# A macaron block with slot attention: the attention output projection in another PSUM bank, and the second FFN two rounds sooner

**Profiler page.** The page is one execution under the profiler, slowest core; times in us unless marked ns, Lnnn a source line. Parts: engine busy times, 40 slices in busy tenths (PEclk is TensorE's granted clock), DMA queues, the critical chain, the costliest instruction groups (busy, mean ns, idle before and its releaser), DMA issues. The chain is left out here.

```text
span 3060.7 us, 102828 instructions
## 1 busy us (share of the span) xinstructions
PE 2930.8 (96%) x34624; PEld 2555.0 (83%) x34624; DVE 2675.9 (87%) x4371; ACT 1844.9 (60%) x5448; POOL 2050.0 (67%) x3191
## 2 busy tenths in 40 slices
PE   5999999999999999789999999999899999999999
PEld 4888888888888888678888888888688888888888
DVE  7999999999999998378888888888799999999998
ACT  2777777777777777777777777777222222222222
POOL 5788888888888887366666666666655555555553
PEclk9999999999999999899999999999899999999999
DMA  4455555555555555456666666665333333333332
GB/s 107 113 139 137 137 137 137 137 137 137 137 137 137 137 137 140 152 147 171 176 171 174 173 172 175 172 174 150 88 79 76 75 76 77 75 76 77 75 76 58
DMA packets 814248, 387.11 MB, mean 126 GB/s; under 512 B 586068, under 2 KB 748244, under 8 KB 814168
## 3 DMA queue, kind: packets, MB, share of 16 engines
q1 hardware_dynamic: 814168, 386.07, 49.0%
HBM read 184.49 MB, written 134.22 MB: 104 GB/s over the span
## 5 line engine op out<-in xcount | busy, mean ns | idle before, releaser
L767 PE MATMUL banks<-ffn_xT_hl,w_hl 128*128 128x128 f16 x12288 | 729.3, 219 | 0.0
L499 PE MATMUL banks<-w_hl,midT_hl 128*128 128x256 f16 x6144 | 712.8, 273 | 6.4 <-DVE low_hl L687 5.8
L767 PEld LDWEIGHTS banks<-ffn_xT_hl,w_hl 128*128 128x128 f16 x12288 | 703.9, 98 | 3.9 <-issue 0.6
L499 PEld LDWEIGHTS banks<-w_hl,midT_hl 128*128 128x128 f16 x6144 | 595.5, 98 | 75.9 <-DVE midT_hl L681 7.8
L660 DVE TENSOR_TENSOR_SCAN runmax<-restart,banks 128x1024 f32<-128x1024 f32 x256 | 585.5, 2287 | 8.1 <-PE banks L747 0.2
L599 ACT ACTIVATE midT_hl<-banks 128x1024 f16<-128x1024 f32 x256 | 261.7, 1022 | 291.8 <-PE banks L779 291.4
L681 DVE SCALAR_TENSOR_TENSOR midT_hl<-banks,midT_hl 128x1024 f16<-128x1024 f32 x256 | 312.0, 1219 | 90.1 <-ACT midT_hl L599 89.9
L298 POOL TENSOR_TENSOR ffn_xT_hl<-ffn_xT,ffn_xT_hl 128x256 f16<-128x256 f32 x256 | 189.5, 740 | 281.4 <-ACT ffn_xT_hl L293 278.9
L665 DVE TENSOR_TENSOR step<-runmax 128x1024 bf16<-128x1024 f32 x256 | 338.6, 1323 | 8.9
L499 PE MATMUL banks<-wqkfv_hl,att_xT_hl 128*128 128x512 f16 (+1 forms) x1536 | 294.8, 329 | 2.0 <-issue 1.4
L577 POOL TENSOR_TENSOR x_res<-x_res,half_b 128x256 f32<-128x256 f32 x256 | 269.1, 1051 | 17.5 <-DMA x_res<-x 17.3
(11 more groups left out here) (142 smaller groups left out, 6824.5 us busy)
## 6 DMA issues: line engine op xcount, KB each, us to landing
projected<-qkvf_out SPq DMA_DIRECT2D x128, 384.0 KB, 2.4
ffn_xT<-ffn_blocks SPq DMA_DIRECT2D x1024, 32.0 KB, 2.0
gates_d<-gates_out SPq DMA_DIRECT2D x128, 256.0 KB, 2.8
gates<-gates_d SPq DMA_DIRECT2D x128, 256.0 KB, 3.7
qkv<-projected SPq DMA_DIRECT2D x128, 256.0 KB, 2.8
x_in<-in_L_attn_x SPq DMA_DIRECT2D x128, 128.0 KB, 2.6
x_res<-in_L_attn_x SPq DMA_DIRECT2D x128, 128.0 KB, 2.3
x<-x_out SPq DMA_DIRECT2D x128, 128.0 KB, 2.2
```

The source lines that it names most:

```text
L499: last = nc.tensor.matmul(dst, left(lp, k), right(rp, k), start=(k == 0 and lp == rp), stop=(k == blocks - 1 and lp == 1))
L767: nc.tensor.matmul(mid_ps[t.slot][:, cols], w1_hl[:, wp, k, cols], xT_hl[:, t.ring, xp, k], start=(c % PER_BANK == 0 and k == 0 and wp == xp),
```

**Starting point.**

- median of 3 runs: 3061.09 us (3058.4 to 3061.35)
- the profiled execution: its time, and its span: 3062.39 us, 3060.7 us
- PE busy: 2930.8 us (96%)
- DVE busy: 2675.9 us (87%)
- POOL busy: 2050.0 us (67%)
- ACT busy: 1844.9 us (60%)
- 0 to 1110 us: first FFN and the projections of attention
- about 1110 to 2172 us: the rest of those, and attention
- 2172 to 3060.7 us: second FFN

**Task.**

```python
x = x + 0.5 * ffn(layernorm(x)); x = x + attention(layernorm(x)); x = x + 0.5 * ffn(layernorm(x))

# ffn: 16 groups of 64 columns; in each group only the column with the largest mask logit is kept
mask_logits = einsum('bl,lxy->bxy', x @ m1, m2) + mb
mid = relu((x @ w1)[argmax column of each group]);  res = mid @ w2[those rows] + b2

# attention: 4 heads of 64, 64 slots, sequences of 512 tokens (4 tiles); s = 1 - exp(f)
q, k = silu(x @ Wq), silu(x @ Wk);  v = x @ Wv;  f = log_sigmoid(x @ Wf) / 8
hk = hk * exp(f) + outer(k, s);  p = softmax(q * scale @ hk)
hv = hv * exp(f) + outer(s, v);  o = p @ hv          # step by step over the sequence
return (o * rsqrt(mean(o * o) + eps) * g_norm_w) @ Wo
```

**Change tried.** The output projection of attention is written to the upper half of bank 6 (beside the transposed Pt) instead of bank 7 (beside o), except in the last four tiles, and the waits of read_out, project_out and transpose_Pt follow that. VectorE's order in an attention round is changed: make_St comes before decay_Hk, and turn_o comes last. decay_Hv multiplies whole 128 x 128 blocks with the mask own_head in place of the two 64-row diagonal parts. The second FFN begins two rounds sooner, and the sums of its first two rows are made in bank 0.

```diff
@@ -507,7 +507,7 @@
                     prepare(eng)
             return stage
 
-        def ffn_phase(src, dst, base, starts_at, low_ps, res_ps, projected=None):
+        def ffn_phase(src, dst, base, starts_at, low_ps, res_bank, first_res_bank=None, projected=None):
 
             src_t = src.rearrange("(t p) d -> t p d", p=P)
             dst_t = dst.rearrange("(t p) d -> t p d", p=P)
@@ -520,6 +520,15 @@
 
             def is_first(t):
                 return isinstance(t.n, int) and t.row == 0
+
+
+            FIRST = 0 if in_first else 2
+
+            def in_first_bank(t, lag=0):
+                return isinstance(t.n, int) and 0 <= t.row - lag < FIRST
+
+            def res_ps(t):
+                return first_res_bank if in_first_bank(t) else res_bank
 
             def on_sync(sp):
                 def load_residual(t):
@@ -694,7 +703,7 @@
                     if in_first:
                         after(dve, norm2.centred, t, lag=2)
                     nc.vector.scalar_tensor_tensor(x_out[:, t.slot],
-                                                   res_ps, FFN_SCALE,
+                                                   res_ps(t), FFN_SCALE,
                                                    x_res[:, t.slot], ALU.mult, ALU.add).then_inc(out_made, 1)
 
                 def blocks_of_x1(t):
@@ -758,6 +767,7 @@
                         pe.wait_ge(S["logit_made"], tiles)
                         pe.wait_ge(S["decay_col_made"], tiles // CHUNKS * (CHUNKS - 1))
                         pe.wait_ge(S["PtT_made"], tiles)
+                        pe.wait_ge(S["att_res_added"], tiles - LAST)
                     after(pe, mid_low_made, t, lag=2)
 
                     for c in range(KF):
@@ -791,7 +801,7 @@
                     after(pe, norm.low_made, t)
                     after(pe, low_low_made, t, lag=1)
                     after(pe, low_h1_made, t, lag=1)
-                    if in_first:
+                    if in_first or in_first_bank(t, lag=4):
                         after(pe, out_made, t, lag=4)
                     three(low_ps, lambda p, k: m1_hl[:, p, k], lambda p, k: xT_hl[:, t.ring, p, k],
                           KD).then_inc(low_done, 1)
@@ -800,15 +810,15 @@
                     if is_first(t) and in_first:
                         pe.wait_ge(highs_made, 4)
                         pe.wait_ge(lows_made, 4)
-                    elif is_first(t):
+                    elif isinstance(t.n, int) and t.row == FIRST and not in_first:
                         pe.wait_ge(S["o_raw_made"], tiles)
                         pe.wait_ge(S["att_res_added"], tiles)
                     after(pe, mid_low_made, t)
                     after(pe, out_made, t, lag=1)
-                    if in_first:
+                    if in_first or in_first_bank(t):
                         after(pe, low_h1_made, t, lag=-3)
                         after(pe, low_low_made, t, lag=-3)
-                    three(res_ps,
+                    three(res_ps(t),
                           lambda p, k: midT_hl[:, t.slot, p, k], lambda p, k: w2_hl[:, p, k],
                           KF).then_inc(res_done, 1)
 
@@ -852,7 +862,7 @@
             bank_G, bank_T, bank_state, bank_pair = bank(0), bank(1), bank(2), bank(3, 2)
             bank_logits, bank_PtT, bank_o = bank(5), bank(6), bank(7)
             L_ps, col_ps = bank_logits[:, 0:D], bank_logits[:, D:D + PAIRS]
-            o_ps, out_ps = bank_o[:, 0:D], bank_o[:, D:2 * D]
+            o_ps = bank_o[:, 0:D]
             PtT_ps = bank_PtT[:, 0:D]
             G_ps, decay_ps = bank_G[:, 0:D], bank_G[:, D:2 * D]
 
@@ -923,6 +933,10 @@
                     lag += 1
                 after_chunk(eng, sem, t, counted, lag)
 
+            def out_ps(t):
+
+                return (bank_o if isinstance(t.n, int) and t.n >= tiles - LAST else bank_PtT)[:, D:2 * D]
+
             def on_sync(sp):
                 def load_gates(t):
                     after(sp, S["St_made"], t, lag=4)
@@ -1162,19 +1176,15 @@
                                                 ).then_inc(S["Hk_made"], 1)
 
                 def decay_Hv(t):
-                    if isinstance(t.n, int) and t.n == 0:
-
-                        nc.vector.memset(state[:, :, 1], 0.0)
+
                     if t.chunk:
                         after_chunk(dve, S["decay_col_made"], t, LATER)
                         after_chunk(dve, S["state_sum_made"], t, EARLIER, lag=1)
                         after(dve, S["o_done"], t, lag=2)
-                        for z in range(2):
-                            own = slice(z * HD, (z + 1) * HD)
-                            last = nc.vector.tensor_tensor(
-                                state[own, t.slot, 1, :, own], state_sum[own, 1, :, own],
-                                decay_col[own, t.ring].rearrange("p (a c) -> p a c", c=1).broadcast_to([HD, PAIRS, HD]),
-                                ALU.mult)
+                        for a in range(PAIRS):
+                            last = nc.vector.scalar_tensor_tensor(
+                                state[:, t.slot, 1, a], state_sum[:, 1, a], decay_col[:, t.ring, a:a + 1],
+                                own_head[:, :], ALU.mult, ALU.mult)
                         last.then_inc(S["Hv_made"], 1)
 
                 def divide_o(t):
@@ -1196,13 +1206,13 @@
                     after_dma(dve, res_loaded, t)
                     after_dma(dve, att_stored, t, lag=2)
 
-                    nc.vector.scalar_tensor_tensor(x_out[:, t.slot], out_ps, HD ** 0.5 / S_ATT,
+                    nc.vector.scalar_tensor_tensor(x_out[:, t.slot], out_ps(t), HD ** 0.5 / S_ATT,
                                                    x_res[:, t.slot], ALU.mult, ALU.add
                                                    ).then_inc(S["att_res_added"], 1)
 
                 return Phase([(divide_o, -2), (decay_Hv, 0), (k_low, 1), (scale_logits, 0),
-                               (mask_AB, 1, 2), (finish, -5), (add_states, 0), (decay_Hk, 1), (turn_o, -3),
-                               (invert_totals, 0), (make_St, 2)],
+                               (mask_AB, 1, 2), (finish, -5), (add_states, 0), (make_St, 2), (decay_Hk, 1),
+                               (invert_totals, 0), (turn_o, -3)],
                              tiles, base, UNROLL, LONGEST_LAG, starts_at)
 
             def on_tensor(pe):
@@ -1280,7 +1290,6 @@
                     pe.wait_ge(S["AB_masked"], t.n + 3)
 
                     after(pe, S["o_raw_made"], t, lag=1)
-                    after(pe, S["att_res_added"], t, lag=4)
                     with_state(t, o_ps, PtT[:, t.slot], 1, S["Hv_made"], masked[:, t.slot, :, 1],
                                qkv[:, t.ring, 2], S["o_done"])
 
@@ -1333,15 +1342,18 @@
                         pe.wait_ge(lows_made, 6)
                     after(pe, S["o_low_made"], t)
 
-                    after(pe, S["o_raw_made"], t, lag=-3)
+                    after(pe, S["PtT_made"], t, lag=-4)
                     after(pe, S["att_res_added"], t, lag=1)
-                    three(out_ps, lambda p, k: oT[:, t.slot, p, k], lambda p, k: wo_hl[:, p, k],
+                    if isinstance(t.n, int) and t.n == tiles - LAST:
+                        pe.wait_ge(S["o_raw_made"], tiles)
+                    three(out_ps(t), lambda p, k: oT[:, t.slot, p, k], lambda p, k: wo_hl[:, p, k],
                           KD).then_inc(S["proj_done"], 1)
 
                 def transpose_Pt(t):
                     after(pe, S["Pt_made"], t)
 
                     after(pe, S["PtT_made"], t, lag=1)
+                    after(pe, S["att_res_added"], t, lag=5)
                     for a in range(PAIRS):
                         last = nc.tensor.transpose(PtT_ps[:, a * P:(a + 1) * P], Pt[:, t.slot, a * P:(a + 1) * P],
                                                    ident32[:, :])
@@ -1389,12 +1401,14 @@
         gates_by_tile = gates_d.rearrange("(t p) n d -> t p n d", p=P)
 
         ATTENTION_AT = tiles + 3
-        SECOND_AT = ATTENTION_AT + tiles + 3
+        SECOND_AT = ATTENTION_AT + tiles + 1
+        LAST = 4
         sync_1, gpsimd_1, scalar_1, vector_1, tensor_1 = ffn_phase(
-            a["x"], x1, 0, 0, bank(0)[:, d_model:d_model + P], bank(0)[:, 0:d_model], projected)
+            a["x"], x1, 0, 0, bank(0)[:, d_model:d_model + P], bank(0)[:, 0:d_model], projected=projected)
         sync_2, gpsimd_2, scalar_2, vector_2, tensor_2 = attention_phase(x1, projected, x2, ATTENTION_AT)
         sync_3, gpsimd_3, scalar_3, vector_3, tensor_3 = ffn_phase(
-            x2, out, tiles, SECOND_AT, bank(0)[:, 0:P], bank(7)[:, 0:d_model])
+            x2, out, tiles, SECOND_AT, bank(0)[:, 0:P], bank(7)[:, 0:d_model],
+            bank(0)[:, d_model:2 * d_model])
 
         with nc.Block() as block:
             @block.sync
```

**Estimate beforehand.** In attention it took TensorE as nearest to its limit, losing time only to short waits; in the handoff TensorE was partly idle. The sum was 3061 - 15 (attention) - 13 (handoff) = 3033 us, range 3018 to 3050 us.

**Effect.** About level: a run takes 0.25% less time than it did.

| | before | after |
|---|---|---|
| median | 3061.23 us (18 runs, 3058.4 to 3066.3) | 3054.78 us (18 runs, 3051.56 to 3058.81) |
| span of the profiled execution | 3060.7 us | 3051.4 us |
| ratio | | 0.9975, 95% interval 0.9969 to 0.9981 |

What follows compares the result with a forecast made beforehand.

Steps and rivals of the forecast that it cites:

- St placed earlier removes one of them: Attention: St, placed ahead of decay, transpose and reciprocal, is ready about 0.9 us sooner, removing TensorE's wait of 14.5 us in 739.
- The 22 us of the two waits: Attention: TensorE's waits for St and att_x_out shrink by 22 us together in 739 us, about 27 us over 128 tiles.
- turn_o comes some 0.6 us later: Attention: its transfer, o_high and exp_sums stand behind turn_o, so a little over half of 27 us, 15 us, is expected.
- the way to a slower kernel: Attention: late turn_o delays o_high and exp_sums, each round 0.3 us longer, giving 3086 us; chance of slower 0.06.
- The discount: Attention: the cut from about 27 us to 15 us, made because turn_o comes some 0.6 us later.
- The bank takes half of the wait for att_x_out: Attention: read_out still waits for masked, 0.3 us sooner, once in four tiles; half the 15.7 us wait goes, 8 us.
- decay_Hv costs the same in both forms: Attention, VectorE: the two forms of decay_Hv cost about the same.
- Beginning two rounds sooner is worth 13 us: Handoff: two second-FFN rounds laid over attention's drain save at most 14 us plus some clock, less VectorE's argmax; 13 us counted.
- The clock can be kept from falling: Handoff: beginning the second FFN two rounds sooner can keep TensorE's granted clock, mean 0.79, from falling; worth some time.

**Why the gain was 6 to 8 us and not 28.**

The forecast was 28 us: 15 from attention (a wait for St and half of a wait for a PSUM bank, cut by almost half for a later turn_o) and 13 from beginning the second FFN two rounds sooner. With the second FFN put back to its old round, the attention part gave 7.4 us (3061.4 to 3054.0 us), and the earlier beginning gave nothing (3054.0 to 3054.8 us). Put side by side, the runs take the change apart. Each line adds one part to the line above it, so a share holds for this order of adding.

| kernel | median, us | the part's share |
|---|---|---|
| before | 3061.4 and 3061.0 | |
| + second FFN two rounds sooner, first sums in bank 0 | 3064.9 | +3.4 to +3.9 |
| + output projection out of o's bank | 3049.9 | -15.0 |
| + new form of decay_Hv | 3051.1 | +1.2 |
| + VectorE's new order (the full change; kernel before beside it 3061.2) | 3054.8 | +3.7 |
| the same, with turn_o moved ahead of make_St | 3015.6 | -39.1 |

The 1.2 us of decay_Hv are within the scatter of the runs. The 3.7 us of the order are only just clear of it, and the two were measured on different chips: 0.9961 (0.9947 to 0.9975) of the kernel before without it, 0.9975 (0.9969 to 0.9981) with it. Of the 15 us of the bank 6 only undo what the earlier beginning costs with the old bank; the two together gave 11 us. The bank alone, with the second FFN at its old round, was not run.

**The main cause.** The gain comes from the one part that was counted lowest, the bank of the output projection, 15 us in this order of adding; the two parts on which most of the forecast rested brought none. VectorE's new order frees TensorE of its waits for St (14.5 us down to 3.3 us in 739 us) but puts turn_o last, and the late turn_o gives the time back: its transfer to oT, which was ready 0.67 us before ScalarE took it, is now ready 0.10 us before, ScalarE waits 29.8 us for it where it waited 0.5, and through expnG, decay_rows and GpSimd this returns as 43.4 us in which TensorE waits for q_low (7.4 before). With turn_o alone moved ahead of make_St these waits fall to 4.2 us for the transfer, 28.1 us for q_low and 0.7 us for St, and the kernel took 3015.6 us, 39 us less. With VectorE's old order and the new bank the transfer is waited for 2.6 us and St 21.6 us, and the round is almost as long, 6.54 against 6.51 us. The earlier second FFN is worth nothing: with it put back to its old round the kernel took 3054.0 us, and alone on the old kernel it cost 3.4 us.

Point by point:

- *TensorE is bound by short waits in attention, and St placed earlier removes one of them.* The mechanism was right, the wait fell to 3.3 us. Its worth was not what was removed: the wait for q_low (GpSimd) rose from 7.4 to 43.4 us in the same stretch, and with the order put back, the time was 3051.1 us, no worse. (The 22 us of the two waits in 739 us make 26 us over 128 tiles of 6.63 us, not 27.)
- *turn_o comes some 0.6 us later and may take back a part; a little over half of 27 us is left.* This step failed in its size. The path was named, turn_o to o_high to exp_sums, also as the way to a slower kernel; it took back practically all that the early St gave: the steady round is 6.51 us with the new order and 6.54 us with the old order and the same bank, and 6.25 us with turn_o ahead. The discount rested on no row for the slack between the landing of o_blocks and o_high. That slack stood in the trace of before, 0.67 us, and the move took 0.57 us of it. What the wait list showed there, 0.5 us once in 739 us, looked like room.
- *The bank takes half of the wait for att_x_out, 8 us in 739, one wait in four tiles, since read_out still waits for masked.* The size came out for the steady rounds, by luck: against the kernel with only the earlier second FFN the new bank made a round 6.54 in place of 6.63 us, 9 us at the 120th projection. The reason didn't: the wait for att_x_out went whole, 15.6 us, TensorE waited for masked 0.8 us as before, and what came back was a longer wait for St, 22.1 in place of 14.5 us. The bank brought 6 us more in the handoff, which was not counted: there, with the projection in o's bank, read_out waited 2.1 and 0.7 us for att_x_out; the other 3 us have no wait of their own. The Trainium skill, "Perfetto Trace Analysis", section "Matmuls", says that independent groups of matmuls should rotate through different PSUM banks, so that the evacuation of one overlaps the next group. This case agrees, with 3064.9 against 3049.9 us.
- *decay_Hv costs the same in both forms.* Right: 6.54 us a round with either, 1.2 us apart in the median, within the scatter.
- *Beginning two rounds sooner is worth 13 us, at most 14.* This step failed altogether. It took the number of rounds for the time, and held the length of a round fixed. The last eight attention rounds grew from 50.4 to 66.2 us. GpSimd and VectorE had idle time there (busy 6.44 and 6.60 of 10 us in 2121 to 2131 us), but the new steps stand ahead of those that TensorE waits for: the norm of a second-FFN row is 2.1 us of GpSimd (2126.00 to 2128.12 us) just ahead of q_low in rounds that attention still fills, and TensorE waits 1.8 and 2.3 us for it; the first argmax, over 4 us of VectorE, stands ahead of divide_o of the last tile, and TensorE waits 5.7 us. Then 1.8 us for PtT and 2.0 us for x_out, 13.5 us together. In stretches of about the same length TensorE idled 72 - 56.96 = 15.0 us before, 9.5 us of it for oT and the first two argmaxes, and 71 - 56.06 = 14.9 us after: the idle time was not filled, it only got other releasers. With divide_o of the last tile moved ahead of the argmax the 5.7 us went, but waits of 2.0 us for oT and 1.8 us for the argmax came, and the handoff was as long as ever, 72.0 against 71.4 us: no single wait is to blame. What would shorten the handoff stays open.
- *The clock can be kept from falling.* It was not. The mean granted clock over the handoff was 0.88 before and 0.90 after. Before, it fell once, after the idle times around 2150 us, and stayed at the lower level (0.50, 1.2 GHz) for some 17 us; after, it fell four times for about 3 us each, the first two times after the idle times of 1.8 and 2.3 us at 2117 to 2129 us.

One thing stands outside the steady rounds. With turn_o last the first rounds are slow: from the projection of tile 0 to that of tile 14 it took 99.1 us, against 94.7 us before and 94.5 us with the old order and the new bank. These 4.6 us outweigh the 3.3 us that the new order saves in the 104 rounds behind them. The trace shows the same path at work. In some of these rounds, in the kernel before as well, the last transfer lands later than the 4.4 us after turn_o that are usual, by up to 1.9 us before and 3.1 us after. Before, the slack took up a part; now none is left, and ScalarE, St and TensorE are late one after the other:

```profile
1376.58 0.42 ACT L1097 ACTIVATE oT<-oT 128x256 f16<-128x256 f32 x1 [1.90 <-DMA oT<-o_blocks]
...
1377.97 0.41 PE L1233 MATMUL banks<-ident,qkv 128*128 128x128 f32 x2 [1.50 <-DVE St L1111]
```

Why the transfers land late there was not looked into. What stays open too is how the 39 us split between the early St and the early turn_o: an order with turn_o early and St late was not run, nor one with St early and turn_o where it had been.

**What to carry to other kernels.**

When a step is moved later in an engine's order, follow its result through the transfer to the engine that takes it, and read the slack there before pricing the step that was moved ahead: here 0.9 us of St was bought with 0.6 us of turn_o, and one cancelled the other. A list of waits shows no slack; it has to be read from the landing and the step that takes it. A phase that begins n rounds sooner saves n rounds only if the rounds that it is laid over don't grow; look, on each engine, at which of the new steps stand ahead of those that TensorE waits for, as idle time on the engine is not enough. Change such orders one step at a time: here a change of four parts, 0.25% faster as a whole, was one step's place away from 1.5%.

**What the runs showed of the hardware.**

The transfer of o_blocks within the chip, 32 KB in each of its four parts, took a median of 2.0 us from issue to landing before and 2.1 us with turn_o ahead, and the four took 2.6 us to issue one behind the other. So 4.4 us lie between the start of turn_o and the last landing, two thirds of a round, for 128 KB; in the first rounds of attention single ones landed up to 3.7 us after their issue. The Trainium skill, "DMA: Bandwidth & Descriptors", section "Anatomy of one DMA", gives about 2.0 us of fixed cost for a transfer issued by GpSimd, nearly all of it completion and not movement; these are issued by SyncE, and their 2.0 us are close to it.
